# One block for a linear attention, its router and its experts, with a reordered router end

### What does this kernel compute?

```python
def layer1(x):
    q, k, v = split(x @ Wqkv.T + bqkv)                  # 16 heads of 16
    qp, kp = relu(q @ proj), relu(k @ proj)             # 64 features per head
    ctx  = einsum('bhtm,bhtmd->bhtd', qp, cumsum(kp * v))
    norm = einsum('bhtm,bhtm->bht',   qp, cumsum(kp))
    x = layernorm(x + (ctx / (norm + 1e-6)) @ Wout.T + bout)
    w, idx = top_k(x @ router_W + router_b, 2)          # router
    gates  = one_hot(idx) * softmax(w)
    h = layernorm(x) * ln_g[e] + ln_b[e]                # for each expert e
    y = gelu(h @ W1[e] + b1[e]) @ W2[e] + b2[e] + x
    return layernorm(x + sum_e gates[e] * y)
```

### What does the change do?

- Both stages get one and the same block, so that the engines don't meet between them; each engine goes on with the experts when its own part of the router is done.
- The last tile's `delta` (the state update that no later tile reads) is neither computed nor added.
- The scatters of chunk 5 are held back to earlier places in the ring (the last one to `logit` of chunk 6, not to the last `delta`), and ScalarE normalises chunk 6's tokens for the router after the last `turn_out`, not before the last two `collect`.
- The zero stores are issued by ScalarE; SyncE loads the first weights as soon as the table is there, then fetches the first token tile, and the other fetches go into the experts' `start`.
- VectorE scales the second tile's tokens (`affine`) ahead of the first tile's `bias`.

The diff without its changes of indentation:

```diff
+def last_tile(c, t):
+
+    return c == NCH - 1 and t == TPC - 1
...
-    ends = lambda c, t: [(c, "delta", t, "V"), (c, "sel", t, "V")]
+    ends = lambda c, t: [(c, "delta", t, "V")] * (not last_tile(c, t)) + [(c, "sel", t, "V")]
...
-def stage_linear_router(nc, g, a, w, lc):
+def stage_linear_router(nc, block, g, a, w, lc):
...                                                     (scatter_places)
             if c < NCH:
-                return [(c, "sel", 0), (c, "v", 1), (c, "pt", 2 * RG - 1), (c, "sel", 1), (c - 1, "rT", KC - 1),
-                        (c - 1, "logit", 0), (c, "sel", 2), (c, "delta", 3)]
+                return [(c, "delta", 0), (c, "sel", 0), (c, "v", 1), (c, "pt", 2 * RG - 1), (c, "delta", 1), (c, "sel", 1),
+                        (c - 1, "rT", KC - 1), (c - 1, "logit", 0)]
...                                                     (block.sync)
-        sp.wait_ge(s["full"], up_to(slot[NCH - 1, "delta", TPC - 1] + 1))
+        sp.wait_ge(s["full"], up_to(slot[NCH - 1, "delta", TPC - 2] + 1))
...
-        sp.wait_ge(s["tail"], up_to(2))
-        sp.wait_ge(s["bounds"], up_to(1))
-        for e in range(E):
-            row = sp.value_load(runi[0:1, e:e + 1], min_val=0, max_val=E * REGION - P)
-            sp.dma_start(g["slots"][bass.ds(row, P), :], zrow).then_inc(s["zeroed"], 16)
-        sp.wait_ge(s["table"], up_to(2))
         es = g["sems"]["e_"]
         sp.wait_ge(s["wfill2"], up_to(16 * E))
+        sp.wait_ge(s["table"], up_to(2))
+        e = sp.value_load(g["owner"][0:1, 0:1], min_val=0, max_val=E - 1)
+        sp.dma_start(w["w1"][:, 0].unsqueeze(1), a["W1"][bass.ds(e, 1)]...).then_inc(es["wfill0"], 16)
+        row = sp.value_load(g["row"][0:1, 0:1], min_val=0, max_val=E * REGION - P)
         sp.wait_ge(s["zeroed"], up_to(16 * E))
-        fetch_w1(0)
         sp.wait_ge(s["put"], SCATTERS * NCH)
-        for i in range(XS):
-            row = sp.value_load(g["row"][0:1, i:i + 1], min_val=0, max_val=E * REGION - P)
-            sp.dma_start(xs[i], g["slots"][bass.ds(row, P), :]).then_inc(es[f"fetched{i}"], 16)
-        fetch_w1(1)
+        sp.dma_start(xs[0], g["slots"][bass.ds(row, P), :]).then_inc(es["fetched0"], 16)
...                                                     (block.tensor; block.vector has the same test)
         def ends(c, t):
+            if not last_tile(c, t):
                 out = open_item((c, "delta", t), *((c, "pt", t // 2 * RG + r) for r in range(RG)))
...                                                     (block.scalar)
             collect(c, 2)
-            if not more:
-                router_norm(c - 1)
...
         turn_out(NCH - 1)
+        router_norm(NCH - 2)
         norm(NCH - 1)
         router_turn(NCH - 1)
         router_root(NCH - 1)
         router_norm(NCH - 1)
+
+        act.wait_ge(s["tail"], up_to(2))
+        act.wait_ge(s["bounds"], up_to(1))
+        for e in range(E):
+            row = act.value_load(runi[0:1, e:e + 1], min_val=0, max_val=E * REGION - P)
+            act.dma_start(g["slots"][bass.ds(row, P), :], zrow).then_inc(s["zeroed"], 16)
...
-def stage_experts(nc, g, a, w):
+def stage_experts(nc, block, g, a, w):
...                                                     (block.sync)
-        walk(sp, lambda: None, body)
+        def start():
+            for i in range(1, XS):
+                fetch(Tile(0, i))
+                if i == 1:
+                    e = expert(sp, Tile(0, 1))
+                    sp.dma_start(w1[:, 1].unsqueeze(1), a["W1"][bass.ds(e, 1)]...).then_inc(s["wfill1"], 16)
+        walk(sp, start, body)
...                                                     (block.vector)
             affine(Tile(0, 0))
             rename(Tile(0, 0))
             gates()
-            bias(Tile(0, 0))
             affine(Tile(0, 1))
             rename(Tile(0, 1))
+            bias(Tile(0, 0))
...
-    stage_linear_router(nc, g, a, w, lc)
-    stage_experts(nc, g, a, w)
+    with nc.Block() as block:
+        stage_linear_router(nc, block, g, a, w, lc)
+        stage_experts(nc, block, g, a, w)
```

More of the change, by code:

```diff
@@ L1950, in ends @@
-                def ends(c, t):
+                            at_col = (t * KC + jt) * PAIR
+                            tile = 2 * p + t
+                            mm = pe.matmul(outs[r][:, at_col:at_col + PAIR], qkT[band, 2 + jt, tile * P:(tile + 1) * P],
+                                           bd[band, jt, r * PAIR:(r + 1) * PAIR], start=True, stop=True,
+                                           skip_group_check=True)
+                            if t and jt:
+                                mm.then_inc(s["full"], 1)
@@ new lines, in router_turn, with router_logits @@
+            def router_turn(r):
+                pe.wait_ge(s["norm"], up_to(r * TPC + TPC))
+                for kc in range(KC):
+                    out = open_item((r, "rT", kc))
+                    for t in range(TPC):
+                        mm = pe.transpose(out[:, t * P:(t + 1) * P], x1[:, r * TPC + t, kc * P:(kc + 1) * P], ident[:])
+                    mm.then_inc(s["full"], 1)
+            def router_logits(r, t):
+                if t == 0:
+                    open_item((r, "logit", 0), (r, "rT", 0), (r, "rT", 1))
+                out = ps_r[:, slot[r, "logit", 0] % RB, :]
+                for kc in range(KC):
+                    mm = pe.matmul(out[:, t * E:(t + 1) * E], rT[:, kc, t * P:(t + 1) * P], rw[:, kc, :],
+                                   start=(kc == 0), stop=(kc == KC - 1))
+                if t == TPC - 1:
+                    mm.then_inc(s["full"], 1)
@@ new lines, in router_count @@
+            def router_count(r):
+                out = open_item((r, "count", 0))
+                pe.wait_ge(s["picked"], up_to(r + 1))
+                pe.matmul(out[:, 0:TPC * E], tri[:], mk[:].rearrange("p t e -> p (t e)"), start=True, stop=False,
+                          skip_group_check=True)
+                pe.matmul(out[:, 0:TPC * E], ones[:], cum[:, 0:TPC].rearrange("p t e -> p (t e)"), start=False, stop=True,
+                          skip_group_check=True)
+                pe.matmul(out[:, TPC * E:(TPC + 1) * E], ones[:], cum[:, TPC], start=True, stop=True,
+                          skip_group_check=True).then_inc(s["full"], 1)
@@ new lines, in scores @@
+            def scores(c, t, two):
+                k = t * NG + 2 * two
+                if t % 2 == 0 and two == 0:
+                    await_read(*((c, "F", t // 2 * HP + i) for i in range(HP)))
+                pe.wait_ge(s["mask"], up_to(c * (2 * NG * TPC) + 2 * k))
+                for i in range(HG):
+                    for odd in range(2):
+                        h = head_of(2 * two + odd, i)
+                        lo = M * odd
+                        mm = pe.matmul(ps_s[:, odd, i, :], key(h // 2)[lo:lo + M, t * P:(t + 1) * P],
+                                       query(h // 2)[lo:lo + M, t * P:(t + 1) * P], start=True, stop=True)
+                        if i == HG - 1:
+                            mm.then_inc(s["score"], 1)
@@ new lines, in outputs @@
+            def outputs(c, t, grp):
+                k = t * NG + grp
+                if grp == 0:
+                    pe.wait_ge(s["ot"], up_to(c * TPC + t))
+                    if t % 2 == 0:
+                        await_read((c, "v", t // 2))
+                for i in range(HG):
+                    h = head_of(grp, i)
+                    if i % (HG // 2) == 0:
+                        pe.wait_ge(s["mask"], up_to(c * (2 * NG * TPC) + (2 * k + i // (HG // 2) + 1)))
+                    if grp == 0 and i == HG - 1:
+                        if t or c:
+                            await_read((c, "delta", t - 1) if t else (c - 1, "delta", TPC - 1))
+                        if t == 0 and c % NB == 0:
+                            pe.wait_ge(s["state"], up_to(c // NB + 1))
+                    pe.matmul(ps_o[32 * i:32 * i + VW, grp % 2, grp // 2 * P:(grp // 2 + 1) * P], v[:, t, h, :], sm[:, k % 2, i, :],
+                              start=True, stop=False, skip_group_check=True)
+                for i in range(HG):
+                    h = head_of(grp, i)
+                    lo = M * (h % 2)
+                    mm = pe.matmul(ps_o[32 * i:32 * i + VW, grp % 2, grp // 2 * P:(grp // 2 + 1) * P],
+                                   state[lo:lo + M, h // 2, (h % 2) * VW:(h % 2 + 1) * VW],
+                                   query(h // 2)[lo:lo + M, t * P:(t + 1) * P], start=False, stop=True,
+                                   skip_group_check=True)
+                mm.then_inc(s["out"], 1)
@@ L1960, in ends, with turn_out, project_out @@
+                mm.then_inc(s["full"], 1)
+            def turn_out(c):
+                for kc in range(KC):
+                    out = open_item((c, "aT", kc), (c, "sel", TPC - 1))
+                    for t in range(TPC):
+                        mm = pe.transpose(out[:, t * P:(t + 1) * P], ao[:, t, kc * P:(kc + 1) * P], ident[:])
```

(286 more changed lines are left out.)

1192 lines of the change are left out of this document (426 added, 766 removed).

### Where does the old version spend its time?

The page is one execution under the profiler, slowest core; times in us unless marked ns, Lnnn a source line. Parts: engine busy times, 40 slices in busy tenths (PEclk is TensorE's granted clock), DMA queues, the critical chain, the costliest instruction groups (busy, mean ns, idle before and its releaser), DMA issues. The chain is left out here.

```text
span 3283.6 us, 66435 instructions
## 1 busy us (share of the span) xinstructions
PE 3015.9 (92%) x23140; PEld 1703.8 (52%) x23141; DVE 2384.8 (73%) x6464; ACT 1824.1 (56%) x2273; POOL 1437.5 (44%) x737
## 2 busy tenths in 40 slices
PE   4679999999999999999987899989999958999997
PEld 2233333333333333333333566556666748999996
DVE  5689999999999899999975788845665553333334
ACT  5236888888888888888886444432332223111112
POOL 3347787787778778787874001000011131111110
PEclk8788999999999999999999899989999979999999
DMA  5874443223444432344420111030000016555555
GB/s 139 197 203 115 94 83 85 74 67 79 96 96 86 84 72 74 71 96 96 99 67 9 34 26 31 1 103 1 15 17 21 20 55 199 181 179 185 181 178 203
DMA packets 201716, 304.68 MB, mean 93 GB/s; under 512 B 86208, under 2 KB 150560, under 8 KB 199264
## 3 DMA queue, kind: packets, MB, share of 16 engines
q1 hardware_dynamic: 192224, 277.73, 32.8%
q0 software_dynamic: 7632, 22.16, 1.9%
q10 hardware_dynamic: 1584, 1.21, 0.1%
HBM read 238.91 MB, written 62.13 MB: 92 GB/s over the span
## 5 line engine op out<-in xcount | busy, mean ns | idle before, releaser
L904 DVE CUSTOM_DVE_ANT_0 ps_r<-ps_r,toep 128x512 f32<-128x512 f32 x1894 | 1252.5, 715 | 74.6 <-PE ps_r L833 34.9
L1009 ACT ACTIVATE prob<-ps_s,csc 128x1024 f32<-128x1024 f32 x768 | 831.5, 1118 | 164.7 <-PE ps_s L857 142.6
L963 POOL TENSOR_TENSOR tb<-tb,toep 128x1024 f32<-128x1024 f32 x240 | 568.6, 2369 | 268.9 <-ACT tb L999 234.1
L833 PE MATMUL ps_r<-w 96*128 96x512 bf16 x1894 | 647.5, 383 | 8.1 <-DVE mp L904 4.1
L966 POOL TENSOR_TENSOR tb<-tb,mb 128x1024 f32<-128x1024 f32 x256 | 613.4, 2396 | 61.3 <-DVE tb L917 42.5
L873 PE MATMUL ps_o<-prob,vp 128*32 128x256 f32 x8192 | 549.9, 386 | 1.2 <-ACT prob L1006 0.9
L833 PEld LDWEIGHTS ps_r<-w 96*128 96x128 bf16 x1894 | 181.8, 97 | 403.7 <-DVE mp L904 256.2
L873 PEld LDWEIGHTS ps_o<-prob,vp 128*32 128x32 f32 x8192 | 214.1, 109 | 271.3 <-issue 178.1
L1807 POOL DMA_INDIRECT slots_scratch<-l_xh,l_place x64 | 63.2, 987 | 620.3 <-PE ps_lr L1833 389.1
L857 PE MATMUL ps_s<-p 120*128 120x512 bf16 (+1 forms) x1024 | 305.4, 382 | 30.7 <-DVE tb L917 15.1
L857 PE MATMUL ps_s<-w 120*128 120x512 bf16 (+1 forms) x1024 | 306.5, 381 | 10.7 <-ACT tb L999 9.2
(11 more groups left out here) (327 smaller groups left out, 3685.6 us busy)
## 6 DMA issues: line engine op xcount, KB each, us to landing
moe_w<-in_W_dram SPq DMA_DIRECT2D x71, 1024.0 KB, 5.3
w<-scr_scratch SPq DMA_DIRECT2D x176, 192.0 KB
mb<-mrow_scratch SPq DMA_DIRECT2D x16, 2048.0 KB, 8.0
scr_scratch<-part SPq DMA_DIRECT2D x64, 384.0 KB, 7.3
p<-scr_scratch SPq DMA_DIRECT2D x112, 192.0 KB
w<-scr_scratch SPq DMA_DIRECT2D x80, 128.0 KB
moe_pt<-slots_scratch SPq DMA_DIRECT2D x72, 132.0 KB, 2.1
vscr_scratch<-vsb SPq DMA_DIRECT2D x8, 1024.0 KB, 8.9
```

The costliest lines, as they stand in the source:

```text
L833: pe.matmul(ps_r[:, bank, :], buf[:, hh, 0, qt * P:(qt + 1) * P], buf[:, hh, 1, kc * CH:(kc + 1) * CH], start=True, stop=True)\
L904: dve.tensor_tensor_reduce(ps_r[:, bank, :], ps_r[:, bank, :], toep[:, col:col + CH], 1.0, -3.0e38, ALU.mult, ALU.max, mp[:, whose.par, hh ...
L963: pool.tensor_tensor(tb[:, k % DIAGS], tb[:, k % DIAGS], toep[:, col:col + CH].unsqueeze(1) .broadcast_to([P, 2, CH]), ALU.mult).then_inc( ...
L1009: act.activation(prob[:, n % RING], ps_s[:, mine % 2], ACT.Exp, scale=csc[:, qb * TB + kb:qb * TB + kb + 1]).then_inc(s["exp"], 1)
```

### How long did it take before?

| what | value |
|---|---|
| time, median of 3 runs | 3286.98 us (3280.61 to 3294.07) |
| profiled execution | 3285.37 us, span 3283.6 us |
| busy share of the span: PE, DVE, ACT, POOL | 92%, 73%, 56%, 44% |
| token fetch `moe_pt<-slots_scratch`, issue to landing, median of 72 | 2.1 us |
| weight load `moe_w<-in_W_dram` of 1 MB, issue to landing, median of 71 | 5.3 us |
| scatter `slots_scratch<-l_xh,l_place`, issue to landing, median of 64 | 2.4 us |
| zero store `slots_scratch<-moe_pt`, issue to landing, median of 8 | 1.8 us |

### What was expected?

Bound by latency: one chain through all engines from the last attention tile to the first expert tiles, TensorE mostly waiting. 8.2 + 3.8 + 1.0 = 13.0 us of 3287; predicted 3273.5 us, between 3265 and 3281.

### Did it help?

Run time stayed within half a per cent, down by 0.30%.

The changed kernel takes 3275.17 us (median of 14 runs, 3270.21 to 3279.11) against 3284.77 us for the kernel before, run beside it (14 runs, 3279.97 to 3294.07). The ratio is 0.9970, with a 95% interval of 0.9961 to 0.9979: faster by about 0.3%, or 9.6 us by the medians. The profiled execution took 3273.80 us with a span of 3272.1 us.

A forecast was written before the change was run, and what follows sets the result against it.

The forecast's parts named there:

- The last tile's wait: Last attention tile: its transposes can follow the router's count at once instead of waiting for ScalarE's collect; about 8.2 us.
- The hand-over between the blocks: From last scatter to first token transposes: without the meeting TensorE starts when the first tile lands, about 3.8 us earlier.
- the first token fetch: At the hand-over: fetch at about 2708 us, 2.1 us of landing, so TensorE starts near 2710.1 instead of 2713.89.
- the earlier weights: At the hand-over: the first expert's weights leave some 3.5 us earlier.
- The zero stores on ScalarE: At the hand-over: the stores move to ScalarE, idle there, and should land no later than the scatters.
- the way to a slower kernel: ScalarE's register loads and zero stores take twice SyncE's 8.7 us, earlier scatters slow VectorE's masks; near 3292 us; slower 0.03.
- The second tile's affine ahead of the bias: Second expert tile: affine no longer waits for a bias of 1.23 us, of which about 1.0 us reaches TensorE.
- A higher granted clock over the chain: TensorE over the chain with a shorter idle: could add 2 or 3 us to the gain, outside the sum.
- the meeting of the engines: At the hand-over: TensorE starts at 2713.89, after all four fetches, the second weights and the meeting; removing it gives about 3.8 us.

### Why the prediction's total held, and which of its terms did not

The main cause of the measured outcome is one removed wait. In the kernel before, ScalarE's copy of the last attention tile stood behind a normalisation that waited for a scatter held back to the last state update; TensorE's transposes of that tile started 8.23 us behind the last matmul of the router's count. After the change they start 0.14 us before its modelled end, 8.37 us sooner. The kernel before with this reordering alone took 3276.95 us, ratio 0.9978 (0.9967 to 0.9989); the changed kernel without it came to a ratio of 1.0001 (0.9991 to 1.0011).

- **The last tile's wait, forecast as 8.2 us: right.** It measured 8.37 us, and it reached the end, because the chain behind it kept its length within 0.4 us. Of the three edits made for it (earlier scatters, the normalisation behind the last `turn_out`, no last state update) none was run alone.
- **The hand-over between the blocks, forecast as 3.8 us: wrong, it measured -0.2 us.** The step that failed was the first token fetch: it was to be issued at about 2708 us of the old trace, 3.3 us behind the last scatter, to land within 2.1 us and to start TensorE, and the earlier weights were counted as a help. In the changed kernel it is issued 6.49 us behind the last scatter (3.90 in the kernel before), because the 1 MB of weights is now started 0.29 us before the last scatter is issued, and scatters and zero stores land about when that load does (a zero store in 6.0 us instead of 1.8, the load in 6.2 us). It then takes 2.85 us. With those weights and ScalarE's eight loads of the second bias (b2, 1 MB in all) both put later the scatter landed in 2.43 us, the fetch took 2.15 us, and TensorE's first transposes came 5.21 us behind the scatter instead of 9.38. With only the b2 loads later the fetch stayed at 6.42 us, so in the changed kernel it is the weights.
- **The zero stores on ScalarE, said to land no later than the scatters: right, but both land late.** Their issue takes 8.65 us on ScalarE as against 8.68 us on SyncE, not twice as long as the way to a slower kernel had it, and with no load beside them they land in 1.8 us from either queue.
- **The second tile's affine ahead of the bias, forecast as 1.0 us: right.** The gap between the first two ups fell from 2.43 to 1.29 us, by 1.14 us.
- **A higher granted clock over the chain, 2 or 3 us as a possible extra: it did not come.** Between the last tile and the first tokens TensorE was still granted 0.50 to 0.69 (of full speed, so mostly 1.2 GHz of its 2.4), as before.

The 3.8 us were put down to the meeting of the engines, and by the trace most of them were not the meeting's. SyncE's timeline of the kernel before has a 1 MB load on the same queue 1.20 us ahead of the first token fetch, which was issued at 2708.64 (the second row is the second tile's load, the last that SyncE issues before the meeting):

```profile
2707.44 0.42 SPq L1778 DMA_DIRECT2D moe_w<-in_W_dram  x1
...
2713.06 0.39 SPq L1778 DMA_DIRECT2D moe_w<-in_W_dram  x1
```

That fetch took 4.4 us, twice the 2.1 us that is the median of all 72, so it landed at about 2713.0 and the meeting held TensorE for only some 0.85 us more, until 2713.89. So the forecast's 3.8 us are 0.6 us of an earlier issue, 2.3 us of a shorter fetch and 0.9 us of the meeting. In the changed kernel the fetch is 1.5 us shorter and the meeting's 0.85 us are gone, but the fetch is issued 2.6 us later against the last scatter. With both loads later the transposes came 9.15 - 5.21 = 3.9 us sooner than in the kernel before, of which 0.9 us is an earlier issue, 2.2 us a shorter fetch and 0.8 us the meeting. The meeting was not removed alone.

The forecast sum was 13.0 us; the terms measured 8.37 - 0.2 + 1.14 = 9.3 us, and the medians 9.6 us. The predicted 3273.5 us lies 1.7 us under the measured 3275.17 us, and that is partly luck: it was reckoned from 3286.98 us, the median of 3 runs, which is 2.2 us above the later median of 14. Against its own start it forecast 13.5 us for the 9.6 measured. The range held the result although one term in three was missing.

The Trainium skill, "DMA: Bandwidth & Descriptors", section "Queues, rings and completion order", says that the increment of a DMA's semaphore is an ordered write, which lands only after every earlier write of that DMA engine, across its queues. The traces agree as far as they go: with the load in front, the zero store on another queue than the load's landed in 6.0 us, beside the load's 6.2, and a second load issued 1.52 us behind the last scatter added only 0.5 us to the fetch's issue. They don't show that this is the cause: in the changed kernel the DMA engines were 0.95 busy from the last scatter to the first transposes, against 0.49 with both loads later, so the busier engines remain a rival.

The same section says that a DMA engine takes turns between the queues that have work for it. The b2 loads fit that: started 0.34 us behind the issue of the last scatter, with no weights in flight, they still stretched its landing from 2.43 to 4.47 us. How the delay of the scatters divides between order of completion and shared engines stays open; no run separated them.

### What carries over to other kernels?

When a barrier goes and a large load may start earlier, look at which small writes are still in flight and gate the next step: a 1 MB load issued 0.3 us before the last of them moved their landing from 2.43 to 6.16 us (the b2 loads late in both). Price a transfer by the one that stands at that place in the trace, not by the median of all: here 4.4 us against 2.1. Holding the load back is no gain by itself: the first up then waited for its weights and came only 1.7 us earlier with the b2 loads held back too, and 1.9 us later without. A wait that holds up the last item of a pipeline, though its resource is free, is found by what stands in front on the same engine: here a normalisation ahead of a copy on ScalarE, moved behind it along with earlier scatters and without the last state update, was worth 8.4 us by the trace.

### What did the runs show of the hardware?

- The first token fetch of 132 KB takes 2.15 us with no load in flight, the same 2.15 us with the weights started 0.61 us behind it, 2.85 us with b2 loads in flight, 3.63 us with b2 loads ahead of it and the weights 0.61 us behind it, 4.4 us with a 1 MB load issued 1.20 us ahead of it on its own queue (the kernel before), and 5.62 us with a second 1 MB load in front there.
- In some executions TensorE's granted clock falls to 0.50 for some microseconds in the middle of a dense stretch of the last chunk, and in others it does not. Five of the eight kernels' profiles have it, the changed kernel's among them; those of the kernel before, of the changed kernel with the b2 loads later and of the one with a second load early have not. From ScalarE's copy of the chunk's third tile to the last matmul of the count it takes 9.44 or 9.45 us without it and 11.56 to 11.78 us with it, so it costs 2.1 to 2.3 us. The kernel before has two such falls earlier in the attention (0.56 to 0.76 from 2410 to 2420 us, where the changed kernel had 1.00, and 0.62 to 0.69 from 2595 to 2605 us), and there its steps from tile to tile are 2.6 and 1.5 us longer than the changed kernel's. The windows of TensorE for the last chunk (stretch, length, busy time, granted clock, DMA share, GB/s): the changed kernel, the changed kernel with the old end of the router, and the one with the b2 loads later:

```profile
2646.00:2650.00 4.00, 4.00 (x45) 0.50 0.05 12
```

```profile
2648.00:2651.00 3.00, 3.00 (x26) 0.50 0.12 45
```

```profile
2647.00:2650.00 3.00, 2.99 (x54) 1.00 0.07 16
```

TensorE is busy through all three stretches. Traces that are compared piece by piece have to be lined up behind such a dip, or it is taken for a part of the change.
